# Loads of an adjacency matrix dealt out over two DMA queues, chunk by chunk

## The chip, the cores and the metric

The kernel runs on one core of a Trainium2 chip. The metric is the device time of one execution in microseconds; lower is better. Engines are named as the profile names them: PE is TensorE, DVE is VectorE, ACT is ScalarE, POOL is GpSimd and SP is SyncE. SP and ACT each own a queue of DMA instructions (SPq, ACTq); the transfers of both run on the same sixteen DMA engines. In the profile SP's queue is q1 and ACT's is q10.

## What is computed

x is 8192 x 64, adj is 8192 x 8192 of zeros and ones (268 MB in float32), W is 64 x 128.

```python
h = jnp.maximum(_layernorm(x, axis=-1), 0.0)
deg = jnp.sum(adj, axis=1, keepdims=True)
nb_agg = adj @ h / jnp.maximum(deg, 1.0)
out = jnp.concatenate([h, nb_agg], axis=1) @ W.T
return x + jax.nn.relu(out)
```

## The kernel before

**Layout.** The launch reorders adj on the host, so that each load reads one contiguous stretch of memory for each of the 128 partitions. The 8192 rows of the output are eight groups of 1024. The first seven (LAST = 7) are whole groups: one group is NP = 32 pieces, a piece is 128 x 2048 float32 (1 MB), and S = 4 pieces are a chunk of 4 MB, with a row of 32 KB in each partition. So a whole group is NCH = 8 chunks and the seven are 56. The eighth group is done in two parts of 16 pieces; they arrive in loads of 2 MB (two to a chunk), and the last of them in smaller ones (TAIL, line 170).

**The ring.** ring in SBUF holds 16 pieces, that is SLOTS = 4 chunks. Chunk k of a group goes to slot k % 4. slot_landed[s] counts the loads of a slot. A slot may be loaded again when TensorE has used its pieces (pieces_used) and VectorE has added them (pieces_added). SP does all of this: lines 193 and 194 load the first four chunks, reload (line 196) waits for the two counts and issues the load of the chunk four further on, the loop at line 202 runs over the first six whole groups, and the lines behind it take the last whole group and the two parts (lines 215 and 222).

**TensorE** multiplies each piece with the projected features, 64 columns of weights by 512 columns of adj, and sums into the bank agg (line 603, in the parts line 614). It also sums degrees by matmuls with ones (lines 626 and 635). For chunk 4 of each of the first six groups it does that from the ring itself (direct), for the others from the sum of pieces that VectorE has made. Chunk 0 of the next group is taken within the same turn of the loop, with the root term and the degrees of the group before it, which end in the bank deg (line 641).

**VectorE** adds the pieces of a group up, elementwise: the first two chunks into lead (open_group), the rest into acc (rest_of_group), all on line 451. In the first six groups it leaves chunk 4 out; in the seventh it adds all 32 pieces. After chunk 1 of the next group comes finish (lines 480 to 494): it waits for deg, inverts the degrees, multiplies the aggregate, adds the root term, applies relu, adds x and leaves the group's output in x_t. The counter finished goes up with it.

**ScalarE** copies layer norm and projection data at the start. In its loop (line 343) it copies agg (line 337) and the degree quarters (line 341) for each group, then waits for finished and issues the store of the group's 256 KB (line 347). For the eighth group other projections are needed: hp_last (line 355) copies rows of h_t, project_last on TensorE (line 587) makes one of eight, proj_last_out (line 359) copies it out. MAKES (line 185) says after which chunk of the seventh group each is made: two after chunk 1, two after 2, two after 3, one after 5 and one after 6. Six of the eight lie in x_t, in columns of groups whose outputs were stored before. The last one, MAKES[7], lies where the output of the sixth group is: so ACT issues the store out[LAST - 2] (line 369), waits until it has landed (line 370), and then copies (hp_last(MAKES[7][1])). TensorE takes that projection between chunk 6 and chunk 7 of the seventh group, in order.

Of the kernel before, what the change touches and what calls it, by code (L numbers as in the profile page):

```python
# [5 lines left out]
def gnn_layer(nc: bass.Bass, x: bass.AP, adj: bass.AP, adj_parts: bass.AP, w: bass.AP, out: bass.AP):  # L6
# [8 lines left out]
    RING = adj.shape[1]  # L15
    PIECE = adj.shape[3]
    NG, _, C = out.shape
    PARTS = adj_parts.shape[0]
    PC = C // PARTS
    S = 4  # L20
    SLOTS = RING // S
    CHUNK = S * PIECE
    NP = adj.shape[0] * RING // (NG - 1)
    NCH = NP // S
# [12 lines left out]
    LAST = NG - 1  # L37


    def by_group(a):  # L40
        a = a.rearrange("(g r) (j s) p c -> g (r j) (s p c)", r=NP // RING, s=S)
        return a.rearrange("g j (q e) -> g j q e", q=P)

    chunks = by_group(adj)
    chunks_ahead = by_group(adj[NP // RING:])
    last_chunks = adj_parts.rearrange("r (j s) p c -> r j (s p c)", s=S).rearrange("r j (q e) -> r j q e", q=P)
# [5 lines left out]
    with ctx:  # L52
# [6 lines left out]
        def sem(name):  # L59
            return ctx.enter_context(nc.semaphore(name))  # L60
# [48 lines left out]
        def proj_last_bank(f):  # L109
            at = f * C  # L110
            return x_t[:, at:at + C] if at < KEPT else proj_more[:, at - KEPT:at - KEPT + C]
# [3 lines left out]
        slot_landed = [sem(f"slot_landed{s}") for s in range(SLOTS)]  # L115
# [25 lines left out]
        pieces_used = sem("pieces_used")  # L141
        pieces_added = sem("pieces_added")
# [15 lines left out]
        def slot(k):  # L158
            return ring[:, k % SLOTS * CHUNK:(k % SLOTS + 1) * CHUNK]
# [23 lines left out]
        part_landed = [sem(f"part_landed{i}") for i in range(2 * SLOTS)]  # L183

        MAKES = [(1, 0), (1, 6), (2, 1), (2, 7), (3, 2), (3, 3), (5, 4), (6, 5)]
        FOLDED = WHOLE + RING + CLOSED + FOLDS + 1

        @block.sync
        def _(sp):

            for c in range(0, CH, 2):
                sp.dma_start(xh[:, c * CW:(c + 1) * CW], x[:, c * CW:(c + 1) * CW]).then_inc(x_landed[c], 16)
            for k in range(SLOTS):
                sp.dma_start(slot(k), chunks[0, k]).then_inc(slot_landed[k], 16)

            def reload(g, k, src):

                sp.wait_ge(pieces_used, g * NP + (k + 1) * S)
                sp.wait_ge(pieces_added, g * NP + (k + 1) * S)
                sp.dma_start(slot(k), src).then_inc(slot_landed[k % SLOTS], 16)  # L200

            with sp.Fori(0, LAST - 1) as g:
                for k in range(NCH):
                    ahead = k + SLOTS
                    reload(g, k, chunks[g, ahead] if ahead < NCH else chunks_ahead[g, ahead - NCH])
            for k in range(NCH):
                ahead = k + SLOTS
                if ahead < NCH:
                    reload(LAST - 1, k, chunks[LAST - 1, ahead])
                    continue  # L210
                sp.wait_ge(pieces_used, (LAST - 1) * NP + (k + 1) * S)
                sp.wait_ge(pieces_added, (LAST - 1) * NP + (k + 1) * S)
                for i in range(2):
                    at = i * CHUNK // 2
                    sp.dma_start(slot(k)[:, at:at + CHUNK // 2], last_chunks[0, ahead - NCH][:, at:at + CHUNK // 2]
                                 ).then_inc(part_landed[2 * (ahead - NCH) + i], 16)
            for i, (at, width) in enumerate(TAIL):
                m = at // CHUNK
                if at % CHUNK == 0:
                    sp.wait_ge(pieces_used, WHOLE + (m + 1) * S)  # L220
                    sp.wait_ge(pieces_added, WHOLE + (m + 1) * S)
                sp.dma_start(ring[:, at:at + width],
                             last_chunks[1, m][:, at % CHUNK:at % CHUNK + width]).then_inc(tail_landed[i], 16)
# [35 lines left out]
        def _(act):  # L259
            for c in range(1, CH, 2):  # L260
                act.dma_start(xh[:, c * CW:(c + 1) * CW], x[:, c * CW:(c + 1) * CW]).then_inc(x_landed[c], 16)
            act.dma_start(w_rows[:, :], w[:, :]).then_inc(w_landed, 16)

            def w_out():

                act.wait_ge(acc_read, 1)
                act.wait_ge(w_zeroed, 1)
                for v, wide in enumerate((w1, w2)):
                    act.wait_ge(w_spread, v + 1)
                    for half in range(2):  # L270
                        q = slice(half * D, (half + 1) * D)
                        nc.scalar.copy(wide[q, q], p_mm[v][q, 0:D]).then_inc(w_ready, 1)
# [62 lines left out]
            def copy_aggregate(used):  # L335
                act.wait_ge(pieces_used, used)
                nc.scalar.copy(agg_sb[:, :], agg[:, :]).then_inc(agg_read, 1)  # L337

            def copy_quarters(n):
                act.wait_ge(acc_read, n + 2)  # L340
                nc.scalar.copy(quarters_sb[:, :], quarters[:, :]).then_inc(quarters_read, 1)  # L341

            with act.Fori(0, LAST - 2) as g:
                copy_aggregate(g * NP + NP)
                copy_quarters(g)
                act.wait_ge(finished, g + 2)
                act.dma_start(out[g], x_t[:, bass.ts(g, C)]).then_inc(out_stored, 16)

            def hp_last(f):

                j = f // 2
                src = h_t[:, j * CW:(j + 1) * CW].rearrange("f (a v b s) -> f s v a b", a=S, v=2, s=S)
                dst = proj_last_bank(f).rearrange("f (s v a b) -> f s v a b", s=2, v=2, a=S)
                for i in range(2):
                    nc.scalar.copy(dst[:, i], src[:, f % 2 * 2 + i]).then_inc(hp_last_ready, 1)  # L355

            def proj_last_out(n):
                act.wait_ge(projected_last, n + 1)
                nc.scalar.copy(proj_last_bank(MAKES[n][1]), p2_banks[n % 4][:, :]).then_inc(proj_last_ready, 1)

            copy_aggregate(WHOLE - NP)
            copy_quarters(LAST - 2)
            act.wait_ge(out_stored, 16 * (LAST - 2))
            for n in range(7):
                hp_last(MAKES[n][1])
            for n in range(6):
                proj_last_out(n)
            act.wait_ge(finished, LAST)
            act.dma_start(out[LAST - 2], x_t[:, (LAST - 2) * C:(LAST - 1) * C]).then_inc(out_stored, 16)
            act.wait_ge(out_stored, 16 * (LAST - 1))  # L370
# [187 lines left out]
        def _(pe):  # L558
# [176 lines left out]
            for k in range(1, NCH):  # L735
                whole_chunk(LAST - 1, k, direct=None)
                for n, (after, _) in enumerate(MAKES):
                    if after == k:
                        project_last(n)
# [89 lines left out]
```

## Time and profile before

| | us |
|---|---|
| three runs | 645.85, 645.92, 646.12 (median 645.92) |
| the profiled execution | 645.77, of which its span is 644.0 |
| PE busy | 547.0 (85%) |
| DVE busy | 556.5 (86%) |
| ACT busy | 49.5 (8%) |
| DMA, mean over the span | 272.85 MB, 424 GB/s |

The span runs from the first to the last instruction that the profiler recorded. Busy shares are means over the whole span. The page also has, by fortieths of the span, the rate of the DMA engines: it is between 417 and 437 GB/s in all slices but the first (372) and the last (211).

### The profile page before, as it was taken

What the parts mean: (1) busy time and instruction counts of PE and PEld (TensorE: products, weight loads), DVE (VectorE), ACT (ScalarE), POOL (GpSimd) and SP (SyncE); (2) the same over time, 40 slices, a digit from 0 to 9 for tenths busy, and PEclk for the clock granted to TensorE, in tenths of its full rate; (3) what the DMA queues carried; (4) which work ended last, traced back from release to release, by engine and by line L of the source; (5) the groups of instructions that cost most, each with busy time, mean ns of one, the idle gap of its engine ahead of it and who ended that gap; (6) DMA issues with size and microseconds to landing.
All of it is one profiled execution on the core that took longest, in us unless ns stands there. A gap on an engine that the chain in (4) does not pass through costs nothing.

```text
span 644.0 us, 6410 instructions
## 1 busy us (share of the span) xinstructions
PE 547.0 (85%) x2610; PEld 187.3 (29%) x2610; DVE 556.5 (86%) x332; ACT 49.5 (8%) x88; POOL 3.6 (1%) x23
## 2 busy tenths in 40 slices
PE   3699999788798887888798797986979998899897
PEld 3553332222222222222222222221322342322223
DVE  5799998968989599895998959989597999999997
ACT  5540000000000000000000000000001410000000
POOL 2000000000000000000000000000000000000000
PEclk9599999999898998999989999999989998999999
DMA  9999999999999999999999999999999999999995
GB/s 372 436 428 425 433 436 429 431 435 425 431 436 430 437 429 427 436 430 433 434 429 431 432 431 434 434 429 436 427 431 436 430 427 437 418 427 425 430 417 211
DMA packets 13405, 272.85 MB, mean 424 GB/s; under 512 B 1616, under 2 KB 1872, under 8 KB 3920
## 3 DMA queue, kind: packets, MB, share of 16 engines
q1 hardware_dynamic: 11664, 269.49, 97.5%
q10 hardware_dynamic: 1728, 3.18, 1.3%
q8 instruction: 9, 0.15, 0.1%
q14 instruction: 4, 0.03, 0.0%
HBM read 270.57 MB, written 2.10 MB: 423 GB/s over the span
## 4 chain that ended last, share of the span: by engine, by line
DMA 61%; DVE 21%; PE 16%; issue 1%; ACT 0%; SPq 0%; ACTq 0%; DVEq 0%
DMA ring<-adj 54%; DVE acc L451 11%; DVE lead L451 8%; PE agg L603 8%; DMA ring<-adj_parts 4%; PE agg L614 4%; DMA w_rows<-w 3%; PE p_mm L577 2%; PE x_tr L626 1%; PE deg L655 0%; PE h_tr L565 0%; PE x_tr L565 0%; PE x_tr L635 0%; DVE tmp_sb L480 0%; DVE tmp_sb L486 0%
## 5 line engine op out<-in xcount | busy, mean ns | idle before, releaser
L603 PE MATMUL agg<-ring,proj 128*64 128x512 f32 x1792 | 407.7, 609 | 56.3 <-DMA ring<-adj 54.5
L451 DVE TENSOR_TENSOR acc<-acc,ring 128x2048 f32<-128x2048 f32 x148 | 339.3, 2292 | 46.9 <-DMA ring<-adj 40.8
L603 PEld LDWEIGHTS agg<-ring,proj 128*64 128x64 f32 x1792 | 126.8, 140 | 330.4 <-issue 248.1
L451 DVE TENSOR_TENSOR lead<-lead,ring 128x2048 f32<-128x2048 f32 x46 | 105.4, 2292 | 19.0 <-DMA ring<-adj 16.4
L614 PE MATMUL agg<-ring,x_t 128*64 128x512 f32 x192 | 43.8, 598 | 2.6 <-DMA ring<-adj_parts 1.7
L337 ACT COPY agg_sb<-agg 128x512 f32<-128x512 f32 x9 | 5.3, 585 | 445.9 <-PE agg L603 405.5
L626 PE MATMUL x_tr<-ring,ones 128*32 128x512 f32 x192 | 21.8, 595 | 15.5 <-DMA ring<-adj 15.5
L614 PEld LDWEIGHTS agg<-ring,x_t 128*64 128x64 f32 x192 | 13.3, 136 | 31.6 <-issue 27.4
L451 DVE TENSOR_TENSOR lead<-ring 128x2048 f32<-128x2048 f32 x9 | 20.6, 2288 | 2.1 <-DMA ring<-adj 2.1
L451 DVE TENSOR_TENSOR acc<-lead,ring 128x2048 f32<-128x2048 f32 x9 | 20.6, 2289 | 0.5 <-issue 0.2
L626 PEld LDWEIGHTS x_tr<-ring,ones 128*32 128x32 f32 x192 | 5.8, 109 | 31.3 <-issue 31.3
L548 DVE TENSOR_TENSOR lead<-lead,ring 128x1024 f32<-128x1024 f32 x11 | 13.5, 1225 | 1.5 <-DMA ring<-adj_parts 0.7
L614 PE MATMUL agg<-ring,proj_more 128*64 128x512 f32 x60 | 13.6, 594 | 0.8 <-DMA ring<-adj_parts 0.8
L341 ACT COPY quarters_sb<-x_tr 128x512 f32<-128x512 f32 x9 | 5.3, 586 | 76.5 <-PE x_tr L626 54.4
L577 PE MATMUL p_mm<-w,proj 128*128 128x128 f32 x64 | 9.9, 319 | 1.4 <-ACT proj L300 1.4
L565 PE MATMUL x_tr<-ident,proj 128*128 128x128 f32 x32 | 5.7, 340 | 5.8 <-DMA proj<-x 5.8
L577 PEld LDWEIGHTS p_mm<-w,proj 128*128 128x128 f32 x64 | 9.1, 226 | 3.6 <-ACT proj L300 2.0
L406 DVE TENSOR_REDUCE neg_mean<-proj 128x16 f32<-128x1024 f32 x4 | 4.9, 1214 | 5.7 <-DMA proj<-x 5.7
L355 ACT COPY x_t<-h_t 128x256 f32<-128x256 f32 x12 | 7.3, 691 | 13.7 <-DMA out<-x_t 13.7
L689 PE MATMUL p_mm<-w_rows,spread_rows 128*128 128x64 f32 x4 | 1.1, 435 | 8.4 <-DMA w_rows<-w 8.4
L641 PE MATMUL deg<-quarters_sb,pick 128*128 128x512 f32 x14 | 7.9, 645 | 0.0
L678 PE MATMUL x_tr<-h_t,w 128*128 (+1 forms) x14 | 7.9, 645 | 0.0
(92 smaller groups left out, 161.1 us busy)
## 6 DMA issues: line engine op xcount, KB each, us to landing
ring<-adj SPq DMA_DIRECT2D x56, 4096.0 KB, 28.9
ring<-adj_parts SPq DMA_DIRECT2D x12, 2048.0 KB, 26.8
ring<-adj_parts SPq DMA_DIRECT2D x6, 1024.0 KB, 27.7
out<-x_t ACTq DMA_DIRECT2D x7, 256.0 KB, 14.5
ring<-adj_parts SPq DMA_DIRECT2D x3, 512.0 KB, 28.7
proj<-x SPq DMA_DIRECT2D x2, 512.0 KB, 6.0
proj<-x ACTq DMA_DIRECT2D x2, 512.0 KB, 7.4
ring<-adj_parts SPq DMA_DIRECT2D x2, 256.0 KB, 21.5
```

Of the source, the lines that this page charges most:

```text
L337: nc.scalar.copy(agg_sb[:, :], agg[:, :]).then_inc(agg_read, 1)
L341: nc.scalar.copy(quarters_sb[:, :], quarters[:, :]).then_inc(quarters_read, 1)
L355: nc.scalar.copy(dst[:, i], src[:, f % 2 * 2 + i]).then_inc(hp_last_ready, 1)
L451: nc.vector.tensor_tensor(to[:, :], so_far[:, :], piece(j), ALU.add).then_inc(pieces_added, grown)
L548: nc.vector.tensor_tensor(half, before, ring[:, first:first + HALF], ALU.add).then_inc(pieces_added, 1)
L565: last = nc.tensor.transpose(banks[b][:, i * P:(i + 1) * P], src[:, at:at + P], ident[:, :])
L577: last = nc.tensor.matmul(p_mm[b][:, i * P:(i + 1) * P], proj[:, at:at + P], w2[:, :], start=True, stop=True)
L603: last = nc.tensor.matmul(agg[half * D:(half + 1) * D, :], proj_of((k * S + i) * TP + t), at[:, t, half, :], start=(k == i == t == 0), sto ...
L614: last = nc.tensor.matmul(agg[tile % 2 * D:(tile % 2 + 1) * D, :], proj_last(tile), ring[:, at + t * C:at + (t + 1) * C], start=(tile < 2) ...
L626: last = nc.tensor.matmul(quarters[i * Q:(i + 1) * Q, :], ones[:, 0:Q], at[:, t, half, :], start=(first and t < 2), stop=(final and t >= t ...
L641: return nc.tensor.matmul(deg[:, :], pick[:, 0:P], quarters_sb[:, :], start=True, stop=True)
L678: nc.tensor.matmul(root[:, :], w1[:, :], h_t[:, columns], start=True, stop=True).then_inc(root_ready, finishes)
```

## The change

SP now issues the loads of even chunks of the whole groups only, ACT those of odd chunks. SP's list at the start is x, x, chunk 0, chunk 2; ACT's is x, x, w, chunk 1, chunk 3. Each load is as large as before, with the same rows, slots, semaphores and waits. Both parts of the eighth group stay with SP. reload has become a function of the engine. In ACT's loop the reloads for chunks 1, 3 and 5 stand ahead of copy_aggregate, and the one for chunk 7 between copy_aggregate and copy_quarters, so the store of a group is issued behind it. In the seventh group ACT issues the reload for its chunk 1 (a load of chunk 5) after proj_last_out(3), and that for its chunk 3 (a load of chunk 7) after proj_last_out(5), ahead of the store out[LAST - 2].

```diff
--- before.py
+++ after.py
@@ -185,35 +185,36 @@
         MAKES = [(1, 0), (1, 6), (2, 1), (2, 7), (3, 2), (3, 3), (5, 4), (6, 5)]
         FOLDED = WHOLE + RING + CLOSED + FOLDS + 1
 
+
+        def reload(eng, g, k):
+
+            ahead = k + SLOTS
+            src = chunks[g, ahead] if ahead < NCH else chunks_ahead[g, ahead - NCH]
+            eng.wait_ge(pieces_used, g * NP + (k + 1) * S)
+            eng.wait_ge(pieces_added, g * NP + (k + 1) * S)
+            eng.dma_start(slot(k), src).then_inc(slot_landed[k % SLOTS], 16)
+
         @block.sync
         def _(sp):
 
             for c in range(0, CH, 2):
                 sp.dma_start(xh[:, c * CW:(c + 1) * CW], x[:, c * CW:(c + 1) * CW]).then_inc(x_landed[c], 16)
-            for k in range(SLOTS):
+            for k in range(0, SLOTS, 2):
                 sp.dma_start(slot(k), chunks[0, k]).then_inc(slot_landed[k], 16)
 
-            def reload(g, k, src):
-
-                sp.wait_ge(pieces_used, g * NP + (k + 1) * S)
-                sp.wait_ge(pieces_added, g * NP + (k + 1) * S)
-                sp.dma_start(slot(k), src).then_inc(slot_landed[k % SLOTS], 16)
-
             with sp.Fori(0, LAST - 1) as g:
-                for k in range(NCH):
-                    ahead = k + SLOTS
-                    reload(g, k, chunks[g, ahead] if ahead < NCH else chunks_ahead[g, ahead - NCH])
-            for k in range(NCH):
-                ahead = k + SLOTS
-                if ahead < NCH:
-                    reload(LAST - 1, k, chunks[LAST - 1, ahead])
-                    continue
+                for k in range(0, NCH, 2):
+                    reload(sp, g, k)
+            for k in range(0, NCH - SLOTS, 2):
+                reload(sp, LAST - 1, k)
+            for m in range(SLOTS):
+                k = NCH - SLOTS + m
                 sp.wait_ge(pieces_used, (LAST - 1) * NP + (k + 1) * S)
                 sp.wait_ge(pieces_added, (LAST - 1) * NP + (k + 1) * S)
                 for i in range(2):
                     at = i * CHUNK // 2
-                    sp.dma_start(slot(k)[:, at:at + CHUNK // 2], last_chunks[0, ahead - NCH][:, at:at + CHUNK // 2]
-                                 ).then_inc(part_landed[2 * (ahead - NCH) + i], 16)
+                    sp.dma_start(slot(k)[:, at:at + CHUNK // 2], last_chunks[0, m][:, at:at + CHUNK // 2]
+                                 ).then_inc(part_landed[2 * m + i], 16)
             for i, (at, width) in enumerate(TAIL):
                 m = at // CHUNK
                 if at % CHUNK == 0:
@@ -260,6 +261,8 @@
             for c in range(1, CH, 2):
                 act.dma_start(xh[:, c * CW:(c + 1) * CW], x[:, c * CW:(c + 1) * CW]).then_inc(x_landed[c], 16)
             act.dma_start(w_rows[:, :], w[:, :]).then_inc(w_landed, 16)
+            for k in range(1, SLOTS, 2):
+                act.dma_start(slot(k), chunks[0, k]).then_inc(slot_landed[k], 16)
 
             def w_out():
 
@@ -341,7 +344,10 @@
                 nc.scalar.copy(quarters_sb[:, :], quarters[:, :]).then_inc(quarters_read, 1)
 
             with act.Fori(0, LAST - 2) as g:
+                for k in range(1, NCH - 1, 2):
+                    reload(act, g, k)
                 copy_aggregate(g * NP + NP)
+                reload(act, g, NCH - 1)
                 copy_quarters(g)
                 act.wait_ge(finished, g + 2)
                 act.dma_start(out[g], x_t[:, bass.ts(g, C)]).then_inc(out_stored, 16)
@@ -358,13 +364,20 @@
                 act.wait_ge(projected_last, n + 1)
                 nc.scalar.copy(proj_last_bank(MAKES[n][1]), p2_banks[n % 4][:, :]).then_inc(proj_last_ready, 1)
 
+            for k in range(1, NCH - 1, 2):
+                reload(act, LAST - 2, k)
             copy_aggregate(WHOLE - NP)
+            reload(act, LAST - 2, NCH - 1)
             copy_quarters(LAST - 2)
             act.wait_ge(out_stored, 16 * (LAST - 2))
             for n in range(7):
                 hp_last(MAKES[n][1])
-            for n in range(6):
+            for n in range(4):
                 proj_last_out(n)
+            reload(act, LAST - 1, 1)
+            for n in range(4, 6):
+                proj_last_out(n)
+            reload(act, LAST - 1, 3)
             act.wait_ge(finished, LAST)
             act.dma_start(out[LAST - 2], x_t[:, (LAST - 2) * C:(LAST - 1) * C]).then_inc(out_stored, 16)
             act.wait_ge(out_stored, 16 * (LAST - 1))
```

## Rows read from the trace of the kernel before

**Rows 1.** The page, parts 1 and 3: busy time of the engines, and the DMA queues

```profile
PE 547.0 (85%) x2610; PEld 187.3 (29%) x2610; DVE 556.5 (86%) x332; ACT 49.5 (8%) x88; POOL 3.6 (1%) x23
...
q1 hardware_dynamic: 11664, 269.49, 97.5%
q10 hardware_dynamic: 1728, 3.18, 1.3%
```

**Rows 2.** Windows: us, busy of each engine, PE clock, DMA share, GB/s

```profile
156.36:194.60 38.24, 33.00 (x140) 9.76 (x140) 34.20 (x15) 1.17 (x2) 0.00 (x0) 0.96 1.01 434
```

**Rows 3.** The chain that ended last, in order of time: start, us, what

```profile
153.62 2.30 DVE acc L451
...
156.13 29.26 DMA ring<-adj
```

**Rows 4.** The timeline of DVE: start, us, line, operation, tiles, idle before it

```profile
35.01 2.28 DVE L451 TENSOR_TENSOR lead<-ring 128x2048 f32<-128x2048 f32 x1
...
156.36 9.27 DVE L451 TENSOR_TENSOR acc<-acc,ring 128x2048 f32<-128x2048 f32 x4 [0.45 <-DMA ring<-adj]
166.07 9.27 DVE L451 TENSOR_TENSOR acc<-acc,ring 128x2048 f32<-128x2048 f32 x4 [0.44 <-DMA ring<-adj]
...
498.76 9.27 DVE L451 TENSOR_TENSOR lead<-lead,ring 128x2048 f32<-128x2048 f32 x4 [2.79 <-DMA ring<-adj]
...
514.43 53.81 DVE L451 TENSOR_TENSOR acc<-acc,ring 128x2048 f32<-128x2048 f32 x23
...
575.77 0.72 DVE L480 STREAM_TRANSPOSE tmp_sb<-deg 128x512 f32<-128x512 f32 x1 [0.61 <-PE deg L641]
...
607.07 4.62 DVE L451 TENSOR_TENSOR lead<-lead,ring 128x2048 f32<-128x2048 f32 x2 [1.16 <-DMA ring<-adj_parts]
...
627.09 10.35 DVE L548 TENSOR_TENSOR lead<-lead,ring 128x1024 f32<-128x1024 f32 x8 [0.74 <-DMA ring<-adj_parts]
```

**Rows 5.** The timeline of PE in the seventh group and behind it

```profile
538.04 8.62 PE L603 MATMUL agg<-ring,proj 128*64 128x512 f32 x32 [3.12 <-DMA ring<-adj]
...
554.87 1.16 PE L587 MATMUL p_mm<-w,x_t 128*128 128x128 f32 x8
557.57 7.09 PE L603 MATMUL agg<-ring,proj 128*64 128x512 f32 x32 [1.54 <-DMA ring<-adj]
...
574.61 1.13 PE L641 MATMUL deg<-quarters_sb,pick 128*128 128x512 f32 x2
```

**Rows 6.** Issue to landing of lines 192, 261, 194, 262, 347, 377 and 385

```profile
DMA to landing us min/median/max: 4.9/6.0/7.0
...
DMA to landing us min/median/max: 5.1/7.4/9.6
...
DMA to landing us min/median/max: 16.6/31.1/45.3
...
DMA to landing us min/median/max: 19.0/19.0/19.0
...
DMA to landing us min/median/max: 14.4/14.5/14.7
...
DMA to landing us min/median/max: 10.7/10.7/10.7
...
DMA to landing us min/median/max: 1.7/1.7/1.7
```

**Rows 7.** The timeline of ACT and its queue in the seventh group

```profile
517.51 0.59 ACT L359 COPY proj_more<-p_mm 128x512 f32<-128x512 f32 x1 [0.31 <-PE p_mm L587]
...
527.24 0.37 ACTq L369 DMA_DIRECT2D out<-x_t  x1
541.51 1.24 ACT L355 COPY x_t<-h_t 128x256 f32<-128x256 f32 x2 [13.70 <-DMA out<-x_t]
```

**Rows 8.** Windows of PE at the start: us, busy, PE clock, DMA share, GB/s

```profile
26.00:28.00 2.00, 2.00 (x11) 0.50 0.88 377
```

**Rows 9.** The waits of SP's queue: for whom, us in total, times, longest

```profile
SPq L199 <- DVE acc L451: 286.9, 32, 13.0
```

## The prediction

> **What bounds the kernel now.** I read the page's busy shares and queues first [rows 1]. TensorE and VectorE are each busy 85 to 86% of the span, but packets of the one queue that carries the adjacency matrix fill 97.5% of the sixteen DMA engines' time and the other queue's 1.3%: 98.8% together. In an undisturbed stretch the rate is 434 GB/s [rows 2]. So nearly all of the span is the transfer of 272.85 MB, and a change of queue moves no byte of it. The question is whether the DMA engines stay fed, and whether the consumers still finish close behind the last byte.
>
> Then the chain of waits [rows 3]: a chunk lands, VectorE adds its last piece at 153.62, SP issues the reload at 156.13, it lands after 29.26 us, which is three chunks of 9.7. The reload waited behind two other chunks for 19.5 us, so slots have 19 us of slack and the chain is really the rate: a chunk each 9.7 us (166.07 less 156.36 in the timeline gives the same) [rows 4]. I number the 56 chunks of whole groups 0 to 55; the last whole group is 48 to 55, then come four of part 0 and four of part 1.
>
> The third thing to see is VectorE at the end [rows 4]. Chunk 49's adds begin at 498.76, just as it lands, after a wait; from there VectorE has no gap until 575.77: in this group it adds all 32 pieces, with one finish among them. Ahead of the end it is idle only 1.16 us before 607.07 and 0.74 before 627.09. Whatever makes chunk 49, or any later link of VectorE, late by L makes the end late by **L less 1.9**. One later link is a wait of 0.61 us at 575.77 for TensorE's degrees (deg), which end at 575.74 [rows 5].
>
> **The start** doesn't move. ACT's list is x, x, w and now chunk 1; SP's is x, x, chunk 0, 2. The two first x loads, one per queue, land in 4.9 and 5.1 us [rows 6]: the queues share evenly. w is 32 KB, eight 256-byte rows per DMA engine, and still takes 19.0 us (to 20.7) beside 32 KB rows. A 32 KB row on one engine at 434/16 GB/s is 1.2 us, and eight of them 9.7: so the engines go from queue to queue row by row. That still holds for w, and chunk 0 keeps its place. Chunks 1 and 2 then share; 2 lands at about 35 and 1 at about 38, some 10 us later than before, while VectorE wants chunk 1 only after 35.0 + 3 x 2.3 = 42 [rows 4]. That costs nothing; its cover is the layer norm, and 4 us of it are left.
>
> **The steady state.** An even and an odd chunk are now in flight together at half rate. When a chunk lands, the other queue has a part of its own already loaded, so the chunk lands later than before by that part; the lags of an odd and the following even chunk add to 9.7. The total isn't delayed as long as one queue has work. I went through the groups, with 9.3 us of VectorE per chunk [rows 4], 4.1 per finish (from 508.03, the end of chunk 49's adds, to the first add of chunk 50, one add of 2.3 ahead of 514.43), and a reload issued when its slot is free. Chunk 2 runs alone from 18.3 (chunk 0's landing: issued at 1.7, the least of its line's landing times is 16.6) to 20.7, so SP is ahead and chunk 9 lands 5.7 late. Each out store now stands in ACT's queue between two chunks: eight rows of 2 KB, each waiting for a 32 KB row of SP, up to 9.7 us in which SP has the engines alone, until SP is dry, because its next slot waits for the finish. So SP is pushed further ahead. Odd chunks come out 5.5 to 8.3 us late, 7.8 at chunk 49; even ones 1 to 4. Slack of slots falls from 19 us to between 2 and 10, but the queues never run dry together. VectorE waits 2.8 us before each second chunk of a group (the row at 498.76 is one of six alike), and longer after the direct chunk, so it catches up; nothing adds up over groups. ACT's 28 new issues cost below half a microsecond each, and it is busy for 8% of the span [rows 1]. **Step 1: chunk 49 lands 7.8 us late; VectorE ends chunk 55 at 568.2 (514.43 + 53.81) + 7.7 = 575.9.** Bounds: 0 (SP and ACT in step the other way) and 9.7.
>
> **The last whole group.** Chunk 53's reload stands behind proj_last_out(3) on ACT, which ended at 518.1 [rows 7]; TensorE is 7 us later, so about 525, while chunk 51 lands about 526. Chunk 53 starts then, is alone from 527.8 to 531.2 (chunk 54's slot is freed by VectorE at 514.43 + 7.0, the last adds of chunk 50, + 7.8 = 529.2, and the first bytes come up to 1.7 us after an issue, the whole duration of the last store [rows 6]), then shares: 3.9 + 11.6 gives 542.8. Chunk 55 is issued at 538.5 (VectorE done with 51) and begins at 542.8; chunk 54 lands at 550.6; then part 0 follows on SP with 16 KB rows, so ACT gets two bytes in three: 5.8 / (2/3) = 8.7, chunk 55 lands at 559.5, say 560, against 557.5.
>
> Now the order on ACT. out[5] was issued at 527.24, landed in 14.3 us, and ACT waited 13.70 us for it before hp_last at 541.51 [rows 7]. That copy overwrites what the store reads, and project_last(7) needs it, before TensorE may take chunk 55. Before, the store landed 13 us ahead of TensorE's project_last at 554.87 [rows 5], so it cost nothing. In the change the store is issued behind chunks 53 and 55 of the same queue, and starts only after 560. Its own rows then alternate with SP's: beside 16 KB rows such a store took 10.7 us from issue, 9.0 without the 1.7 of an idle one; at least 8 x 0.6 = 4.9. I take 7.5: it lands at 567.5. ACT's two copies take 1.24, the project_last 1.16: chunk 55 begins on TensorE at 570.0 against 557.57, **12.4 late** after an idle of some 11 us. The clock: after a gap of 3.12 us chunk 53 took 8.62 us instead of 7.09 [rows 5], as it would if 3 us of it ran at half speed. I add 1.7 (bounds 0 and 3.6: at the start, after the wait for w, 26 to 28 still shows a granted clock of 0.50 [rows 8], the level of 1.2 GHz, 7.3 us after work resumed at 20.7, and half of that is lost). **Step 2: deg is ready 14.2 late, at 589.9**, since from 557.57 to 575.74 TensorE pauses 0.7 us at most at a time. VectorE (575.9 + 7 for three adds = 583) waits for it. This is later than step 1, so it sets L. **Step 3: 14.2 - 1.9 = 12.3 us at the end.** Slot cover: part 1's second chunk wants its slot at 606.0, which VectorE frees at about 603.6, plus 1.7: just in time.
>
> Span 644.0 + 12.3 = 656.3. The profiled execution took 645.77, 1.8 more than its span and 0.15 less than the median 645.92, so the time is **658.1**. Bounds of the steps: the store landing after 4.9 from 558.5 (563.4) and no clock cost, L 8.4, 652; the store after 10.7 from 561.5, clock 3.6, L 20.7, 664.7, and one starved slot puts it at 667.
>
> A rule against the even share: the Trainium skill, "DMA: Bandwidth & Descriptors", section "Queues, rings and completion order", says that an engine changes queue only at whole packets, typically 9 to 17 descriptors. An engine's share of a load here is 8 rows; the rows of w and of the stores speak for single rows.
>
> **Rivals.**
> Whole loads alternate instead of rows. Then chunks land in the old order, and step 1 is 0. The store still stands behind chunk 55 (557.5) and one half of a part chunk (4.9), and lands at 560 to 566; TensorE begins chunk 55 at about 565.5, 8 late plus clock 1, less 1.9: 7 us, **653**. Against: stores issued at different phases of the chunks all took 14.4 to 14.7 us [rows 6].
>
> Step 1 without step 2: the store isn't held by the loads ahead of it. L is 7.8 and the end 5.9 later, **651.8**. Against: loads of one queue land in order in three chunks' time [rows 3].
>
> The DMA engines run dry, or two streams are slower than one. In a group's turn SP waits for the finish when its queue is just empty; if ACT's load isn't there either, 2 us or more are lost in each of six groups, 12 us, on top of step 3: **670**. It decides where VectorE is over 2 us later than in my walk. A rate lower by 1% costs 6 us as well. For it: only the stores and x show two queues at once so far.
>
> No change, **645.9**: chunk 49 less than 1.9 late, and the store in time. The Trainium skill's same page, section "Issuing engines are not separate DMA queues", says that several issuing engines save only the time of issue; SP's was never what was waited for, as SP itself waits 286.9 us on VectorE [rows 9]. That alone would give 645.9. It speaks of throughput; the order within ACT's queue is what I price.
>
> Faster, **641**: gaps between loads of one queue are filled by the other's, the rate rising from 434 to 437 GB/s for 4.5 us, with both lags small. Against: the engines show no gap at 434 [rows 2]. It decides only if the store doesn't hold TensorE.
>
> **Chances.** Forecast 0.52; whole loads 0.14; step 1 alone 0.08; dry or slower streams 0.10; no change 0.07; faster 0.09. Slower is 0.84, same 0.07, faster 0.09, where within 0.2% (1.3 us) is about what a measurement can't tell from no change. The range of 648.5 to 667 holds the forecast with its bounds, whole loads and step 1 alone, and leaves out no change and faster (0.16) and about half of the driest case.
>
> **What would show it.** Both queues near 49%. ACT waits for out[5] some 25 to 29 us instead of 13.7, TensorE idle 10 us or more ahead of chunk 55 with a fall of the granted clock behind it, VectorE waiting 5 to 8 us at the transpose of deg instead of 0.61, and no wait for DMA after that. Chunk 49's adds begin at 506 and not at 499. Odd chunks late by 5 to 8, even ones by 1 to 4. DMA rate 434 in mid-run. Stores of whole groups land in 16 to 20 us. Wrong: gaps in the DMA engines in mid-run; chunk 55 taken by TensorE before 563; an end where VectorE waited for data.

## The result, and the profile after

The changed kernel takes 657.31 us (median of 5, 656.62 to 657.85) against 645.92 us (5 runs in the same job): ratio 1.0174, 95% interval 1.0159 to 1.0189, so 11.4 us slower. The forecast was 658.1. The profiled execution is the slowest of the five, 657.85 with a span of 656.0; the five spans are 653.8 to 656.0, their median 655.3.

The page of the changed kernel, parts 1, 2 (PE clock and rate in 40 slices) and 3:

```profile
PE 557.3 (85%) x2610; PEld 190.5 (29%) x2610; DVE 556.1 (85%) x332; ACT 49.4 (8%) x88; POOL 3.6 (1%) x23
...
GB/s 379 421 440 424 435 430 434 428 435 432 432 432 433 430 434 430 434 432 430 434 430 434 432 430 434 430 434 432 430 434 432 431 401 429 426 428 428 420 346 8
...
q1 hardware_dynamic: 7632, 152.05, 54.2%
q10 hardware_dynamic: 5760, 120.62, 42.9%
```

The rate holds to the 38th slice, but for a dip to 401 in the 33rd, and the last slice has almost none: the data was there, and the consumers finished one slice behind it. VectorE's work is the same as before to 0.4 us [rows 1]. The forecast of 49% for each queue forgot that both parts of the eighth group stay with SP.

VectorE's timeline of the changed kernel, for the rows of [rows 4] in the seventh group and behind it:

```profile
506.21 9.27 DVE L464 TENSOR_TENSOR lead<-lead,ring 128x2048 f32<-128x2048 f32 x4 [3.32 <-DMA ring<-adj]
...
521.88 53.81 DVE L464 TENSOR_TENSOR acc<-acc,ring 128x2048 f32<-128x2048 f32 x23
...
589.67 0.72 DVE L493 STREAM_TRANSPOSE tmp_sb<-deg 128x512 f32<-128x512 f32 x1 [7.06 <-PE deg L654]
...
619.91 4.62 DVE L464 TENSOR_TENSOR lead<-lead,ring 128x2048 f32<-128x2048 f32 x2
...
635.38 14.27 DVE L561 TENSOR_TENSOR lead<-lead,ring 128x1024 f32<-128x1024 f32 x11
```

Chunk 49 begins 7.45 us later (506.21 against 498.76). The wait for deg has grown from 0.61 to 7.06 us and ends 13.9 later (589.67 against 575.77). Behind it no wait for a transfer is left: the 1.16 and the 0.74 us of [rows 4] are used up. 13.9 less 1.9 is 12.0, and the span is 12.0 longer.

Why deg is late, in the timelines of ACT and then of TensorE:

```profile
538.28 0.33 ACTq L195 DMA_DIRECT2D ring<-adj  x1
538.65 0.44 ACTq L382 DMA_DIRECT2D out<-x_t  x1
566.20 1.21 ACT L361 COPY x_t<-h_t 128x256 f32<-128x256 f32 x2 [30.93 <-DMA out<-x_t]
```

```profile
553.42 7.09 PE L616 MATMUL agg<-ring,proj 128*64 128x512 f32 x32 [1.47 <-DMA ring<-adj]
567.46 2.08 PE L600 MATMUL p_mm<-w,x_t 128*128 128x128 f32 x8 [6.95 <-ACT x_t L361]
569.47 9.08 PE L616 MATMUL agg<-ring,proj 128*64 128x512 f32 x32
```

The store is issued 0.37 us behind the load of chunk 55 and lands after 27.5 us instead of 14.3 [rows 7]. It is also issued 11.4 us later than before (538.65 for 527.24), since ACT first waits until the slot for chunk 55 is free; last_two, below, tells the two delays apart. TensorE ends chunk 54 at 560.5, waits 6.95 us for the projection whose input that copy writes, and begins chunk 55 at 569.47 instead of 557.57 [rows 5]. Then it runs slower: 2.08 for the projection instead of 1.16, and 9.08 for the chunk instead of 7.09.

**How the queues share.** The DMA view of a stretch gives packets, MB and share of the engines for each queue. From 8 to 12 us of the kernel before, q1 carries chunk 0, and 45 of the 48 packets of q10 are under 512 bytes, as the 256-byte rows of w are:

```profile
q1 hardware_dynamic: 48, 1.57, 91.0%
q10 hardware_dynamic: 48, 0.02, 1.8%
```

48 packets against 48: row by row, whatever their size. before_halves, below, bears this out: with chunks in rows of 16 KB instead of 32, w lands after 13.0 us instead of 19.0 and a store after 9.7 instead of 14.5. In the changed kernel, 132 to 134 us and then 134 to 136, around the first group's store on q10:

```profile
q1 hardware_dynamic: 23, 0.69, 79.7%
q10 hardware_dynamic: 27, 0.06, 7.1%
...
q10 hardware_dynamic: 114, 0.82, 97.5%
q1 hardware_dynamic: 15, 0.10, 11.7%
```

While the store's rows stand at the head of q10, q1 has the engines almost alone; then q1 is dry, the rest of the store passes at once and q10's next chunk has them alone. This is the push that the walk through the groups used. The store landed in 10.0 us, sooner than before, since SP ran dry.

**The bytes in flight account for the lag.** The same view from 0 to the moment at which chunk 49 lands, of the kernel before (0 to 498.7):

```profile
q1 hardware_dynamic: 7521, 211.85, 98.8%
q10 hardware_dynamic: 1152, 2.39, 1.2%
```

and of the changed one (0 to 506.1):

```profile
q10 hardware_dynamic: 4776, 108.04, 49.7%
q1 hardware_dynamic: 3994, 109.38, 50.3%
```

Before: q1 less 1.05 MB of x is 210.80, of which 50 chunks of 4.194 are 209.72, so 1.08 MB of later chunks was under way. After: q10 less 1.08 (x, w) and 1.31 (five stores) is 105.65, against 25 chunks of 104.86: 0.79 more. q1 less 1.05 is 108.33: 3.47 more. Together 4.26, so 3.18 MB more than before belongs to chunks that nobody waits for, which is 7.4 us at 430 GB/s. The rate itself is the same: 214.24 MB in 498.7 us and 217.42 in 506.1 are both 429.6 GB/s. Two queues with rows of 32 KB cost no bandwidth. This sum says what the lag consists of, not why SP's queue is ahead; no_stores bears on that.

### The profile page after: what moved, and what is told of

Read it like the earlier page. It is cut to its first block, busy times and chain, and to the rows that moved or that the text cites. A ratio compares the mean times of both kernels' runs of the same rounds, so it can differ in the third digit from the quotient of the medians.

```text
span 656.0 us, 6395 instructions
## 1 busy us (share of the span) xinstructions
PE 557.3 (85%) x2610; PEld 190.5 (29%) x2610; DVE 556.1 (85%) x332; ACT 49.4 (8%) x88; POOL 3.6 (1%) x23
## 4 chain that ended last, share of the span: by engine, by line
DMA 53%; DVE 29%; PE 13%; issue 4%; ACTq 1%; ACT 0%; DVEq 0%
DMA ring<-adj 46%; DVE acc L464 14%; PE agg L616 8%; DVE lead L464 7%; DMA out<-x_t 4%; DMA w_rows<-w 3%; DVE lead L561 2%; PE p_mm L590 1%; PE agg L627 1%; DVE tmp_sb L499 1%; DVE tmp_sb L493 1%; DVE tmp_sb L502 1%; DVE tmp_sb L505 1%; PE x_tr L639 1%; DVE x_t L507 1%
## 5 line engine op out<-in xcount | busy, mean ns | idle before, releaser
L616 PE MATMUL agg<-ring,proj 128*64 128x512 f32 x1792 | 418.0, 622 | 68.8 <-DMA ring<-adj 64.0
L616 PEld LDWEIGHTS agg<-ring,proj 128*64 128x64 f32 x1792 | 129.7, 143 | 350.2 <-issue 264.8
L493 DVE STREAM_TRANSPOSE tmp_sb<-deg 128x512 f32<-128x512 f32 (+1 forms) x9 | 5.9, 651 | 7.8 <-PE deg L654 7.1
L600 PE MATMUL p_mm<-w,x_t 128*128 128x128 f32 x24 | 4.4, 339 | 7.0 <-ACT x_t L361 7.0
```

Of the source, the lines that this page charges most:

```text
L493: nc.vector.transpose(tmp, deg[:, 0:width]).then_inc(finish_chain, 1)
L616: last = nc.tensor.matmul(agg[half * D:(half + 1) * D, :], proj_of((k * S + i) * TP + t), at[:, t, half, :], start=(k == i == t == 0), sto ...
```

## The experiments

Theory: the end is late by the lateness of VectorE's last link ahead of the tail, less its slack; two things make that link late, the bytes in flight beside chunk 49 (step 1) and the store held behind chunks 53 and 55 (step 2), of which the later counts. Rivals: only the store; only the alternation; a cost of two queues as such. "deg" is the start of the transpose of deg on VectorE in the seventh group's finish, 575.77 before. The ratios are to the kernel before in the same job, at 645.86 to 646.21. The last three columns are of each kernel's one profiled execution, the second is the median.

| kernel | us, median | ratio, 95% interval | deg late | less 1.9 | span longer by |
|---|---|---|---|---|---|
| changed kernel | 657.31 | 1.0159 to 1.0189 | 13.9 | 12.0 | 12.0 |
| store_ahead | 652.91 | 1.0082 to 1.0117 | 9.3 | 7.4 | 7.5 |
| last_two | 656.03 | 1.0135 to 1.0169 | 12.8 | 10.9 | 10.9 |
| keep_warm | 654.65 | 1.0119 to 1.0152 | 10.6 | 8.7 | 8.7 |
| own_bank2 | 650.68 | 1.0058 to 1.0091 | 6.4 | 4.5 | 4.6 |
| no_stores | 655.1, one run | | 9.9 | 8.0 | 8.0 |
| parity | 661.57 | 1.0223 to 1.0263 | 16.3 | 14.4 | 14.5 |
| parity2 | 651.91 | 1.0076 to 1.0116 | 7.1 | 5.2 | 5.2 |
| halves_own_bank | 653.47 | 1.0103 to 1.0137 | 9.4 | 7.5 | 7.6 |
| halves_level | 649.56, one run | | 4.8 | 2.9 | 2.9 |
| before_halves | 650.07 | 1.0043 to 1.0077 | 4.5 | 2.6 | 4.6 |

Ten of the eleven follow the rule to 0.1 us, however the link was made late. In the last the transfers themselves are late, and the waits for them stay (1.25 us for 1.16).

**store_ahead: the store at the head.**

```diff
             for n in range(4):
                 proj_last_out(n)
+            act.wait_ge(finished, LAST)
+            act.dma_start(out[LAST - 2], x_t[:, (LAST - 2) * C:(LAST - 1) * C]).then_inc(out_stored, 16)
             reload(act, LAST - 1, 1)
             for n in range(4, 6):
                 proj_last_out(n)
             reload(act, LAST - 1, 3)
-            act.wait_ge(finished, LAST)
-            act.dma_start(out[LAST - 2], x_t[:, (LAST - 2) * C:(LAST - 1) * C]).then_inc(out_stored, 16)
```

> The store of the sixth group is issued ahead of the loads of chunks 53 and 55 on the same queue. Theory: it is queued behind chunk 51 alone, which lands at about 525.5, and lands by 536, ahead of its need at 560; the kernel is left with step 1 and takes 651.4 us, or up to 2 more because chunk 53 now stands behind the store's rows. Rival (not the place in the queue but the wait or the two queues as such make the store slow): it still lands after 560 and the time stays at 657 us.

Measured 652.91. The store is issued at 525.42 and lands after 3.1 us. In ACT's timeline it goes on at 538.53 without a wait for it (what it waits for is a slot, freed by VectorE):

```profile
525.42 0.36 ACTq L378 DMA_DIRECT2D out<-x_t  x1
...
538.53 1.26 ACT L361 COPY x_t<-h_t 128x256 f32<-128x256 f32 x2 [3.38 <-DVE acc L464]
```

The store's place among ACT's loads was what held it; 4.4 us come back. What remains is step 1 and the load of chunk 53, now behind the store. Both queues are nearly empty at that point: the rate is 164 and 262 GB/s from 526 to 528 and from 528 to 530 us, where the changed kernel has 295 and 492. TensorE had to wait 6.57 us for chunk 53 and took 9.63 for it, in its timeline:

```profile
548.12 9.63 PE L616 MATMUL agg<-ring,proj 128*64 128x512 f32 x32 [6.57 <-DMA ring<-adj]
```

**last_two: only chunks 53 and 55 on ACT's queue.** All other reloads and first loads go back to SP; ACT's list from hp_last on stays as in the changed kernel.

> Only the loads of chunks 53 and 55 are on ACT's queue, all others on SP's as before. Theory: chunk 49 lands at 498.8 as before, so step 1 is gone, but the store still waits behind chunk 55 (landing near 558) and lands at 564, TensorE begins chunk 55 some 8 to 9 us late and loses 2 to 3 more to the clock: L about 11, end 9 later, 655 us. VectorE also has a wait of 5 us before chunk 52, which now shares with 53. Rival A (the alternation over all 56 chunks is what costs): within 2 us of 645.9. Rival B (the effects add up instead of the later one setting the end): 651.7, that is 657.3 less the 5.5 of step 1.

Measured 656.03. Chunk 49 begins at 498.67, as before, so step 1 is absent, and yet nine tenths of the loss are there: the store lands at 565.41, TensorE waits 7.57 us for the projection, takes 2.07 and 8.75 for it and the chunk, and VectorE waits 10.11 for deg:

```profile
498.67 9.27 DVE L456 TENSOR_TENSOR lead<-lead,ring 128x2048 f32<-128x2048 f32 x4 [2.78 <-DMA ring<-adj]
...
531.13 0.45 ACTq L374 DMA_DIRECT2D out<-x_t  x1
565.41 1.21 ACT L356 COPY x_t<-h_t 128x256 f32<-128x256 f32 x2 [36.86 <-DMA out<-x_t]
...
588.55 0.72 DVE L485 STREAM_TRANSPOSE tmp_sb<-deg 128x512 f32<-128x512 f32 x1 [10.11 <-PE deg L646]
```

Both rivals fall: two loads of 56 suffice, and the two steps don't add up, since the later one sets the end. The store is issued here 7.5 us earlier than in the changed kernel (531.13 for 538.65) and lands only 0.8 us earlier. So it isn't its late issue that counts, but the loads ahead of it in the queue. The wait of 5 us expected before chunk 52 was 1.93 on VectorE and 4.66 on TensorE.

**keep_warm: the clock's part.**

```diff
                     if after == k:
+                        if n == 7:
+                            pe.wait_ge(proj_last_ready, 5)
+                            for _ in range(6):
+                                nc.tensor.matmul(h_tr[0][:, :], w2[:, :], h_t[:, 0:C], start=True, stop=True)
                         project_last(n)
```

> Six matmuls of no use, some 6.4 us, fill the stretch in which TensorE waits ahead of the last projection. Theory: the granted clock doesn't fall, so that projection takes 1.16 instead of 2.08 us and chunk 55 7.09 instead of 9.08; deg and the end come 2.9 us earlier: 654.4 us. Rival (the longer durations come from the transfers beside them, not from the clock): 657.3 us; and if the extra matmuls end after the wait, later than that.

Measured 654.65, 2.7 less. Windows of TensorE (us, busy, granted clock, DMA share, GB/s), of the changed kernel:

```profile
562.00:566.00 4.00, 0.00 (x0) 0.66 1.02 432
566.00:568.00 2.00, 0.54 (x2) 0.50 1.07 459
568.00:570.00 2.00, 2.00 (x10) 0.50 0.96 410
570.00:572.00 2.00, 2.00 (x6) 0.50 1.01 426
572.00:574.00 2.00, 2.00 (x8) 0.62 1.01 426
```

and of keep_warm:

```profile
562.00:566.00 4.00, 4.00 (x11) 1.00 1.02 434
566.00:568.00 2.00, 1.37 (x9) 1.00 1.04 442
```

In the 7 us without work the granted clock falls to 0.50, 1.2 GHz, and it stays there for some 6 us of the work that follows; with the gap filled it stays at 1.00, and the projection and the chunk take 1.16 and 7.09 again. So of the 13.9 us, 2.9 are the clock's. deg is 3.3 us earlier here; the other 0.4 is the store, which landed at 565.77 instead of 566.20.

**own_bank2: no copy waits for the store.**

```diff
-    KEPT = (LAST - 1) * C
+    KEPT = (LAST - 2) * C
...
-            act.wait_ge(out_stored, 16 * (LAST - 1))
             hp_last(MAKES[7][1])
```

spread_rows, w_rows, rstd and corr, which are used at the start alone, become parts of proj_more to make room. own_bank, the same without this and expected at 651.4 us, gave no time: SBUF had 288 bytes of a partition left for a tensor of 512.

> The last projection has a bank of its own, the copy no longer waits for the store; some small tensors of the start share that bank's room. Theory: VectorE begins chunk 49 at 506.2 and runs without a gap, TensorE takes chunk 55 when it lands, deg is never waited for by more than 1 us, and only step 1 is left: 645.9 + 7.45 - 1.9 = 651.5 us. Rival A (all of the loss is the store's): 646 us. Rival B (TensorE is late at chunk 55 for another reason, as its landing): 655 to 657 us.

Measured 650.68. Chunk 49 still begins at 505.88, 7.1 late; TensorE takes chunk 55 at 561.23, and VectorE doesn't wait for deg, as its row has no wait:

```profile
582.21 0.71 DVE L492 STREAM_TRANSPOSE tmp_sb<-deg 128x512 f32<-128x512 f32 x1
```

So the loss of 11.4 us is 4.7 of step 1 and 6.7 that step 2 adds beyond it. VectorE's transpose of deg comes only 6.4 late, as the old wait of 0.61 us is used up too; that is why it is 4.6 and not 5.2.

**no_stores: what the stores do to the share.** The changed kernel without the five stores in ACT's loop, and the waits for them: the outputs of the first five groups are left out.

> The outputs of the first five groups aren't stored. Theory (each store in ACT's queue lets SP's loads run ahead by up to 5 us of data, until SP is dry): without them the share between the queues stays where the start leaves it, and odd chunks, 49 among them, are 5.5 to 6 us late instead of 7.5: VectorE begins chunk 49 some 5.7 later than before, less 0.6 for each of five stores whose bytes aren't moved. The end still is set by the store of the sixth group: span within 3 us of 653. Rival (the lag of the odd chunks doesn't come from the stores): chunk 49 begins at 506.2 less 3.0.

The span was 652.0, within the 3 us, and chunk 49 begins at 501.86. The bytes not moved are 3.0 to 3.3 us, so it is 6.1 to 6.4 late where the changed kernel is 7.45, between the 5.7 of the theory and the rival. The pattern is clearer than the size. In the changed kernel the second chunk of each group begins at 192.89, 270.01, 349.54, 426.66, that is, 77.1 and 79.5 us apart in turn; without the stores they are 77.7 apart each time. So the stores do swing the share, but they are about 1.2 us of the 7.45, and only in every second group. The rest is there without them: chunk 9, ahead of all stores, begins at 112.96 in the changed kernel, already 5.8 late. That it comes from the slots, an odd chunk's being freed a chunk later than the even one's, is argued and wasn't tried by itself. Nor was what the prediction's walk made of it, that SP gets ahead at the start, where chunk 2 runs alone until w has landed.

**halves_own_bank: both queues on the same chunk.** As own_bank2, with reload split, and ACT issuing its half for every chunk; a slot's semaphore counts 32 for each chunk.

```diff
-            eng.dma_start(slot(k), src).then_inc(slot_landed[k % SLOTS], 16)
+            load_half(eng, k, src)
+
+        def load_half(eng, k, src):
+            at = 0 if eng is nc.sync else CHUNK // 2
+            eng.dma_start(slot(k)[:, at:at + CHUNK // 2], src[:, at:at + CHUNK // 2]).then_inc(slot_landed[k % SLOTS], 16)
```

> As own_bank2, but each chunk is loaded half by SP's queue and half by ACT's, in rows of 16 KB, both in the order of the chunks. Theory (step 1 is the part of the next chunk that is in flight beside the one that is wanted): both queues now carry the same chunk, so no chunk is late by more than 1 us or so, chunk 49 begins at 499 to 500.5 on VectorE and the time is 646 to 648 us. Rival (two queues at once, or 28 loads issued by ACT, cost by themselves): 651.5 us or more, as own_bank2.

Measured 653.47, and the expectation missed by over 5 us: chunk 9 begins at 113.15, 6.0 late (107.18 before). Between 8 and 16 us SP's queue moved 2.9 MB while ACT's, busy with w, moved 0.6, and SP kept much of that lead, 1.7 MB at 113 us, with each queue at about half the packets from then on. Of the 6.0 us, 1.2 are there on one queue too, in before_halves below (chunk 9 at 108.34).

**halves_level: w first, and the stores left out.**

```diff
+            act.dma_start(w_rows[:, :], w[:, :]).then_inc(w_landed, 16)
             for c in range(1, CH, 2):
                 act.dma_start(xh[:, c * CW:(c + 1) * CW], x[:, c * CW:(c + 1) * CW]).then_inc(x_landed[c], 16)
-            act.dma_start(w_rows[:, :], w[:, :]).then_inc(w_landed, 16)
...
-                act.dma_start(out[g], x_t[:, bass.ts(g, C)]).then_inc(out_stored, 16)
```

The outputs of the first five groups are left out here as well.

> halves_own_bank with both queues kept level: w is issued ahead of the x loads instead of behind them, and the outputs of the first five groups aren't stored. In halves_own_bank chunk 5 already waited for and chunk 9 came 6 us late, though both queues ran in the chunks' order: SP's queue had run alone while ACT's carried w, row by row, and kept the lead. Theory (a chunk is late by what the other queue has already moved of later chunks, whatever gave it the lead): with level queues chunk 9 begins at 107 to 108 on VectorE and chunk 49 at 495.5 to 497 (498.8 less 0.65 for each of five stores), against 501.86 in no_stores; the span is 641 to 644 us. Rival (rows of 16 KB in two queues cost by themselves): chunk 49 begins at 501 or later again.

Missed again: chunk 9 at 112.14, chunk 49 at 503.69. The DMA view of 0 to 503.6 says why:

```profile
q1 hardware_dynamic: 7595, 107.66, 50.4%
q10 hardware_dynamic: 7670, 106.56, 49.8%
```

In flight for later chunks are 1.75 MB on q1 and 0.62 on q10, 2.37 against 1.08 before: 3.0 us. The queues still weren't level: from 8 to 16 us 178 packets of q1 were 2.65 MB and 180 of q10 0.79, as ACT's x rows of 4 KB took turns with SP's 16 KB ones. But the larger part is the rate: 214.2 MB in 503.6 us is 425 GB/s, not 430, which is 4.9 us. Together 7.9, against 8.0 measured (503.69 less 498.76, and 3.05 for the stores' 1.31 MB). Whether two level queues with whole rows would have no lag wasn't tried.

**before_halves: halved loads on one queue.** The kernel before, with each chunk as two loads of 2 MB, in rows of 16 KB, from SP.

> The kernel before, all on SP's queue, with each chunk as two loads of 2 MB in rows of 16 KB. In halves_level the two queues had moved 214.2 MB by 503.6 us, 425 GB/s, where one queue with rows of 32 KB had by 498.7 (430 GB/s) and two queues with rows of 32 KB in the changed kernel also 430. If the rows of 16 KB are what costs (one packet more per 32 KB), chunk 49 begins on VectorE at 503 to 504 and the time is 649 to 650 us. If it takes two queues as well, it is 646 us.

Measured 650.07: the halved loads with their smaller rows cost 3.9 us on one queue. Chunk 49 begins at 502.85, 4.1 late, just short of the 503 that was expected. So the rival of a cost of two queues falls, and the larger part of the second miss is explained. It isn't pauses between loads: from 130 to 480 us q1's packets fill 99.9% of the engines' time, against 99.5% with whole chunks, at 429 GB/s instead of 432. Whether the row's length costs or the number of loads, which doubled with it, isn't shown.

**parity and parity2: the queues exchanged.** Odd chunks on SP, even ones on ACT, whose reloads follow the slots in the same manner.

> The same split with the roles exchanged: odd chunks on SP, even ones on ACT; the rest as in the changed kernel, the store of the sixth group behind chunk 54. Theory: now the even chunks are late by 5 to 8 and the odd ones by 1 to 4. Chunk 49 itself is early, but chunk 48 comes 7 to 8 late and VectorE begins 49 at about 503.8 (5.0 late). The store lands some 6 us behind chunk 54, near 559.5, so TensorE begins chunk 55 at about 562.5, deg is 7 late: 651 us. Rival (which chunks are late doesn't matter, since each is held for as long in total): 657 us.

Measured 661.57, 10 more than expected. Chunk 0 was now behind w on ACT's queue, VectorE began at 37.95 instead of 35.01 and TensorE took its first chunk at 37.99, where the changed kernel does at 28.69. No slot was freed in time: from 48 to 54 us no load moved at all. The page shows the rate of the third and fourth slice, 347 and 253, against 428 and 425 before:

```profile
GB/s 380 423 347 253 418 441 430 432 434 436 420 440 424 442 428 430 432 434 433 423 440 426 438 430 430 432 436 424 432 438 430 433 428 431 423 425 429 427 416 107
```

That is about 4.2 MB not moved, 9.7 us: the price of a dry stretch at the start. The 4 us of cover that the prediction has there are chunk 1's; chunk 0 has its own, since it lands at 18.3 and TensorE takes it 10 us later. The second kernel puts chunk 0 back on SP:

```diff
-            for k in range(1, SLOTS, 2):
+            for k in (0, 1, 3):
                 sp.dma_start(slot(k), chunks[0, k]).then_inc(slot_landed[k], 16)
```

> parity with chunk 0 at the head of SP's loads, so that it lands at 18.3 as before. In parity chunk 0 landed behind w, TensorE's start came 3 to 8 us later, its slot was freed late, and the DMA engines moved 347 and 253 GB/s in two slices, which is 10 us of transfers. Theory: that is gone, chunks 48 and 49 begin on VectorE 5 to 7 us late, deg is ready about 7 to 8 late and the time is 651 to 652.5 us, 9 to 10 less than parity. Rival (the exchange of the queues costs in every group): above 657 us.

Measured 651.91, as expected. The order of the same loads over the same two queues is worth 5.4 us. The store, behind one chunk less, lands at 561.53 and its copy is done before TensorE ends chunk 54, so it holds nothing. What makes deg 7.1 late is the landing of chunk 54 itself, taken at 554.87 instead of 547.85 and then at the lower clock for a part:

```profile
554.87 8.78 PE L616 MATMUL agg<-ring,proj 128*64 128x512 f32 x32 [4.27 <-DMA ring<-adj]
563.58 1.16 PE L600 MATMUL p_mm<-w,x_t 128*128 128x128 f32 x8
```

## Why the prediction was right, and where it wasn't

The time, 658.1, lies 0.8 us above the median, and the span, 656.3, is 0.3 above the profiled one and 1.0 above the median of the five. (With the 0.15 us that it names, its last sum gives 658.2.) By its steps:

- **The start costs nothing:** it held, with VectorE's first add at 34.90 (35.01 before). parity, with chunk 0 late, shows the other case.
- **Row by row:** it held, 48 packets against 48. Whole loads in turn (0.14) would have left chunk 49 where it was; it came 7.45 late. The Trainium skill's "DMA: Bandwidth & Descriptors", section "Queues, rings and completion order", has an engine drain a whole packet, typically 9 to 17 descriptors, before it changes queue. The rows decide for single rows here: 48 against 48, where an engine's whole share of a load is 8.
- **Step 1, chunk 49 late by 7.8:** measured 7.45, and VectorE ended chunk 55 at 575.7 against 575.9. But the reason given for the size was too strong: the stores' push is some 1.2 us of it, and 5.8 were there at chunk 9 (5.7 in the walk). Its size at chunk 49 depends on the turn: 6.2 in every second group. The engines stayed fed up to 524 us; from there to 528 the rate was 295 GB/s, 1.3 us of transfers, which the walk didn't have.
- **Step 2:** chunk 53 was expected to land at 542.8 and began at 543.78; chunk 54 at 550.6, began at 553.42. The store was to land at 567.5; ACT went on at 566.20. TensorE began chunk 55 at 569.47 (570.0).
- **The clock's term** was mis-sized. It was put at 1.7 us for one chunk; it is 2.9, 2.0 in the chunk and 0.9 in the projection ahead of it, which the step had left at full speed. The late landing of chunk 54 and the early one of the store shortened TensorE's gap to 6.95 us from the 11 foreseen.
- **deg at 589.9:** it ended at 589.63. That it is so near is in part luck: the store landed 1.3 us early, and the clock's term, in the projection and the chunk, was 1.2 short.
- **The slack, L less 1.9:** it held to 0.1 us in ten kernels. For a link ahead of deg the old wait of 0.61 is slack as well, which the price of step 1 alone (5.9, 651.8) had left out; own_bank2 measured 4.7.
- **What should be seen:** stores of whole groups were said to land in 16 to 20 us; they took 10.0 in the median. This contradicted the walk itself, in which SP runs dry in between and the rest of the store passes at once. ACT's wait for the store was said to be 25 to 29 us; it was 30.93. Even chunks were to be 1 to 4 late; chunk 22 was 4.6 late on TensorE (239.19 for 234.61), and chunk 54 more.

The rival of no change rested on what the Trainium skill says in the section "Issuing engines are not separate DMA queues" of the same page: that several issuing engines save only issue time. The rate of 429.6 GB/s in both kernels agrees with it. It is the order of landing that moved, by 7.4 us.

## What to carry to other kernels

In this kernel, whose transfers hardly pause, moving loads to a second queue left the rate at 429.6 GB/s and delayed the transfer that was wanted next by what the other queue had under way. Expect the same where the engines are as full. Before a small store or load is put in a queue with megabyte loads, ask who waits for it: here it landed behind what was issued ahead of it there, and its rows then took turns with the other queue's rows. And find the engine that has no gap ahead of the end, with its slack; here that one number (1.9 us) turned every local delay into the time of the kernel.

## What the runs showed of the hardware that wasn't expected

- Loads of 2 MB in rows of 16 KB instead of 4 MB in rows of 32 KB cost 3.9 us of 646 on one queue (before_halves): 426 GB/s instead of 430 up to chunk 49. A store beside them landed in 9.7 us instead of 14.5.
- A lead between two queues lasts. In halves_own_bank SP's lead came from the first 16 us; it was still 1.7 MB at 113 us, and chunk 9 was 6 us late, 4.8 more than with the same rows on one queue. Each queue had about half the packets from then on.
- A gap of 6.95 us on TensorE cost 2.9 us afterwards. Short gaps cost 1.5 to 1.7 us or nothing, and their length alone doesn't say which. Chunk 53 in the changed kernel and then in keep_warm:

```profile
543.78 7.09 PE L616 MATMUL agg<-ring,proj 128*64 128x512 f32 x32 [2.12 <-DMA ring<-adj]
...
543.88 8.78 PE L616 MATMUL agg<-ring,proj 128*64 128x512 f32 x32 [2.17 <-DMA ring<-adj]
```

In the kernel before, a chunk took 8.71 us behind a gap of 2.62 at 244.31, and another 7.09 behind one of 2.83 at 283.37.
